# A smaller credit for filler matmuls and an earlier wait in a fused attention and gating kernel

## The edit

The score matmuls of every step name the last Silu of the gate as one of their waits, in place of waits on four PSUM evacuations in the first two steps. And the credit that a step adds takes TensorE's share of it as 3.3 N / 2.4 in place of 3 N / 2.4, where N is the number of query columns: for N = 512 the step adds 292.7 where it added 356.7.

```diff
                     sb_ = sc * NP
-                    w0 = []
-                    if u < 2:
-                        w0 += [evac_psC[2 * par], evac_psC[2 * par + 1]]
+                    w0 = [("sACT", a_gdone)]
                     if u < 4:
                         w0.append(("sACT", v_xnT[NTT - 1]))
...
                     FS["credit"] = min(CCAP, FS["credit"]
-                                       + (172.0 + 2 * N) / 1.2 - 3 * N / 2.4)
+                                       + (172.0 + 2 * N) / 1.2 - 3.3 * N / 2.4)
                     while FS["credit"] >= CHUNK:
```

## The program it belongs to

```python
xn = _layernorm(x, axis=-1)
# attention: 16 heads of 64, causal mask, output projection
q = shape_heads((xn @ wq.T + bq) * scaling)
k = shape_heads(xn @ wk.T + bk)
v = shape_heads(xn @ wv.T + bv)
scores = jnp.einsum('bhtd,bhsd->bhts', q, k)
attn = softmax(scores.astype(float32) + mask, axis=-1).astype(float16)
s = jnp.einsum('bhts,bhsd->bhtd', attn, v)      # heads put side by side
s = s @ wo.T + bo
# gate; the pooled term is folded into the weight
pooled = xn.reshape(..., 1024 // 64, 64).sum(axis=-2)
g = silu(einsum('bsd,od->bso', xn, weight) + pooled @ disha)
x = x + s * g
```

## The kernel as it stood

| what | value |
|---|---|
| time, median of 3 runs | 793.9 us (793.6 to 816.35) |
| profiled execution, its own time | 790.88 us |
| its span, slowest core (all cores) | 789.3 us (782.7 to 789.3) |
| TensorE matmul busy | 647.7 us, 82% |
| ScalarE busy | 341.6 us, 43% |
| VectorE busy | 252.1 us, 32% |
| chain that ended last, share of TensorE | 68% |

### One profiled run, no edit

The page is one execution under the profiler, slowest core; times in us unless marked ns, Lnnn a source line. Parts: engine busy times, 40 slices in busy tenths (PEclk is TensorE's granted clock), DMA queues, the critical chain, the costliest instruction groups (busy, mean ns, idle before and its releaser), DMA issues.

```text
span 789.3 us, 8788 instructions; the slowest of 8 cores (782.7 to 789.3 us)
## 1 busy us (share of the span) xinstructions
PE 647.7 (82%) x2784; PEld 238.2 (30%) x2784; DVE 252.1 (32%) x372; ACT 341.6 (43%) x387; POOL 103.4 (13%) x164
## 2 busy tenths in 40 slices
PE   0543999999999999676888959998876999888665
PEld 0433444444333444221122212232221323222212
DVE  5856644444333100122422343222114222100154
ACT  0322000000000233655377655877892878998500
POOL 0000000000000000442123311131120121221101
PEclk9999999999999999655599976999895999999858
DMA  6230410110100000311101130011002011100022
GB/s 197 89 95 31 157 54 1 53 54 19 35 1 0 1 0 1 114 29 37 41 23 41 55 93 1 27 56 40 27 8 61 20 48 34 34 7 8 14 66 94
DMA packets 25696, 34.86 MB, mean 44 GB/s; under 512 B 4898, under 2 KB 19362, under 8 KB 25652
## 3 DMA queue, kind: packets, MB, share of 16 engines
q1 hardware_dynamic: 23092, 25.91, 11.5%
q0 software_dynamic: 2560, 8.39, 2.8%
HBM read 21.63 MB, written 8.39 MB: 38 GB/s over the span
## 4 chain that ended last, share of the span: by engine, by line
PE 68%; DVE 16%; issue 5%; DMA 5%; ACT 3%; SPq 2%; DVEq 1%; POOL 0%; ACTq 0%; POOLq 0%
PE PS L345 13%; PE PS L684 12%; PE PS L645 10%; PE PS L688 8%; PE PS L370 7%; PE PS L394 7%; PE Q L505 6%; ACT PT L658 3%; DVE OddB L577 3%; DVE OddA L575 3%; DVE L L611 2%; DVE xn L233 2%; DMA xin<-x 2%; DVE st L208 1%; DVE st L210 1%
## 5 line engine op out<-in xcount | busy, mean ns | idle before, releaser
L658 ACT ACTIVATE PT<-PS,neg 128x1024 f16<-128x1024 f32 (+1 forms) x320 | 300.7, 988 | 122.3 <-PE PS L649 119.0
L667 POOL TENSOR_TENSOR PT<-PT,tri 128x256 f16<-128x256 f16 x128 | 86.0, 680 | 619.5 <-ACT PT L658 615.5
L684 PE MATMUL PS<-PT,Vp 128*65 128x512 f16 (+1 forms) x320 | 131.7, 412 | 39.9 <-DVE OddB L577 39.9
L645 PE MATMUL PS<-QT,KT 64*128 64x512 f16 (+1 forms) x320 | 123.9, 388 | 12.3 <-ACT PT L658 9.6
L688 PE MATMUL PS<-PT,Vp 128*65 128x512 f16 (+1 forms) x320 | 125.4, 392 | 0.0
L649 PE MATMUL PS<-QT,KT 64*128 64x512 f16 (+1 forms) x320 | 125.0, 391 | 0.0
L345 PE MATMUL PS<-xnT,wsb 128*128 128x512 f16 x512 | 112.0, 382 | 1.1 <-DVE QT L355 1.1
L575 DVE CAST OddA<-PS 65x512 f16<-65x512 f32 x32 | 22.0, 687 | 246.6 <-PE PS L688 212.4
L400 ACT ACT_TABLE_LOAD x1 | 1.3, 1283 | 182.5 <-PE PS L394 182.5
L505 PE MATMUL Q<-woT,AttnOT 128*128 128x512 f16 x256 | 78.6, 407 | 1.3 <-DVE AttnOT L471 1.1
L645 PEld LDWEIGHTS PS<-QT,KT 64*128 64x128 f16 x320 | 30.1, 94 | 146.4 <-issue 146.3
(11 more groups left out here) (39 smaller groups left out, 356.3 us busy)
## 6 DMA issues: line engine op xcount, KB each, us to landing
out<-esb POOLq DMA_DIRECT2D x32, 256.0 KB, 2.3
xin<-x SPq DMA_DIRECT2D x16, 256.0 KB, 4.8
wbig<-wT SPq DMA_DIRECT2D x8, 512.0 KB, 7.3
QT<-x SPq DMA_DIRECT2D x32, 128.0 KB, 2.5
wsb<-wqT SPq DMA_DIRECT2D x2, 1024.0 KB, 9.2
wsb<-wkT SPq DMA_DIRECT2D x2, 1024.0 KB, 6.9
wsb<-wvT SPq DMA_DIRECT2D x2, 1024.0 KB, 6.4
woT<-woT SPq DMA_DIRECT2D x1, 2048.0 KB, 11.2
```

Source lines behind the costliest of these rows:

```text
L645: g.matmul(PS6[:, 2 * par_ + 0, o:o + n], KT[0:64, p_, sb2:sb2 + NP], QT[0:64, p_, t + o:t + 512], start=True, stop=True),
L658: g.activation(PT[sl_][:, :, o:o + n], PS6[:, 2 * par_:2 * par_ + 2, o:o + n], AF.Exp, bias=neg2[:]), waits=we, inc="sACT")
L667: g.tensor_tensor(PT[sl_][:, :, o:o + NP], PT[sl_][:, :, o:o + NP], t, ALU.mult),
L684: S.emit("tensor", lambda g: g.matmul(psO(0, 65, 0, o, o + n), Vp[:, s_, (2 * p_) * 65:(2 * p_) * 65 + 65], PT[sl_][:, 0, o:o + n], start= ...
```

## Timing with the edit

The kernel now needs 1.7% less time.

The changed kernel takes 778.6 us against 793.75 us, medians of 10 runs each; the ratio is 0.9827, with a 95% interval of 0.9792 to 0.9862. Executions in which the cores of a die ran slower at a lower granted clock are in the medians but not in the ratio, so the change is better taken from the ratio: 13.7 us (11.0 to 16.5). The interval reaches over 0.98, so whether the gain is above 2% stays open. The profiled execution after the change took 783.8 us.

What follows compares the result with a forecast made beforehand. The prediction took TensorE as the bound engine in attention, with ScalarE's exponentials close behind. Its terms summed as 793.9 - 11 - 4 = 779 us, range 769 to 789.

Steps and rivals of the forecast that it cites:

- about eight chunks of the first block: At the end of tc=1, about eight tc=0 output-projection chunks remain; first normalising matmul near tc=2's thirteenth step, reciprocal done.
- the clock was at half after the standstill: In tc=2, TensorE idles 4.90 us at the normalising matmuls, next score at 475.15, and the clock is at 0.50 afterwards.
- the stall: Early tc=2: five steps took 16.5 us, would take 6; about 10 us saved, plus 1 us until the clock is back.
- spreading filler thinner: Attention steps: each can hide 0.15 us of filler before TensorE decides; some 30 more steps carry filler, so 4 us gained.
- the waits at the other two block ends and the drain: Other two block ends and the kernel's end: waits stay because credit is at its cap either way; the drain stays too.
- the new wait on the last Silu: Start of attention: costs nothing visible, since the first exponential stands behind that Silu on ScalarE anyway.
- the sum, 15 us: Whole kernel: 11 us and 4 us taken off 793.9 us, giving 779 us.

## Looking back

### Why the prediction was right, and where two of its terms were off

The main cause of the gain is one wait. In the old kernel TensorE stood 4.5 to 4.9 us before the first normalising matmuls of the second query block (tc=1), because they were issued as soon as the reciprocal that they need had been put on VectorE. Its clock was at half for 23.9 us around this wait, from 3 to 4 us before that reciprocal began until some 20 us after. The lower credit leaves output matmuls of the block before in the queue ahead of them, and by the time they come the reciprocal is done. In the old kernel with these matmuls held back and no other filler in their place, the time fell from 791.5 to 782.4 us, and the block with the wait from 125.8 to 117.0 us; the new kernel with the wait put back took 791.1 us, as the old one did beside it, and the gain was gone.

The other 4.4 of the block's 13.1 us came only with the leftover output matmuls in the queue: with the normalising matmuls held back and empty steps in their place, all eight cores had a second stretch of 13.7 us at the lower clock from the next pair's end on, and in the changed kernel one core of eight had such a stretch. Why that work there keeps the clock up on most cores and not on all is not shown.

Point by point:

- That about eight chunks of the first block would be left over, and that the first normalising matmul would come near the thirteenth step of the third block, was right: it came behind the fifteenth step with no wait, 3.0 us after the reciprocal's end.
- That the clock was at half after the standstill was right, but the standstill did not bring it down. The clock had fallen before, at the end of a pair of heads: the value matmuls ahead of the wait already took 0.63 us. With the normalising matmuls held back the same fall came and was over after 3.4 us. What the wait did was to keep the clock down.
- That the stall was worth 11 us (10 us of standstill and slow steps, 1 us until the clock was back) was right in kind and too small. The block's length fell by 13.1 us, from 125.75 to 112.62. The prediction counted to the thirteenth step and put the rest, until the clock is back, at 1 us; from that step's first score matmul to the one three steps on, where the clock was back, TensorE took 6.15 us before and 3.14 us after, so the rest was 3.0 us. The whole can be checked by the clock: the time at the lower clock fell from 30 to 7 us. Of those 23 us about 4.6 were the standstill, which counts in full, and the other 18.4 count half, 9.2 us, if TensorE decides; together 13.8 us, an estimate near the 13.1 measured.
- That spreading filler thinner would give another 4 us was wrong. The second and fourth blocks kept their lengths (94.9 to 94.6 us, 155.0 to 154.6), and with the lower credit only after the first 110 attention steps the kernel took 1.0024 of the old time. The idea was that a step hides 0.15 us of output matmuls under ScalarE, and that some 30 more steps would carry them. The runs show no such gain. Added up from the code's credits, the filler does reach 24 steps further in the third block and 12 in the fourth, but a step carries one chunk or none either way: in those two blocks 91 steps carry filler before and 100 after. In the second block TensorE was at the lower clock as long as before or longer (24 to 30 us before, 28 to 34 after).
- That the waits at the other two block ends and the drain would stay was right: three of four waits are left, and the part after the last reciprocal takes 39.4 us before and 39.5 us after.
- That the new wait on the last Silu costs nothing was nearly right. The first exponential began 1.3 us after that Silu's end before and 1.9 us after it now, because the first score matmul no longer overlaps with it: 0.6 us.

So the sum, 15 us, came near the measured 13.7 us (11.0 to 16.5, by the ratio) with one term 2 us too small and another 4 us too large: that these two errors are opposite is luck. The 13.1 us of the one block lie near the middle of the interval.

The Trainium skill, "TensorE: Matmul & The Clock Gate", section "Terms", puts the penalty of the clock gate at the throttled time times the share of pulses held back. For 23 us at half that is 11.5 us, an estimate by that page; the measured block got 13.1 us shorter. That rule prices the clock alone, and about 4.6 of the 23 us were a standstill, which costs its full length at any clock. The same page, section "The mechanism" of its Part 3, says that matmuls start and end in program order without reordering. The trace agrees: score matmuls whose operands were ready stood 4.90 us behind the waiting normalising matmul.

### What to carry to other kernels

On an engine that runs its instructions in order, work that fills gaps must not be issued the moment its input has been *started* on another engine. Put some steps of other work ahead of it, here seven or eight steps for a 3.3 us reciprocal; keeping a little old filler in the queue does that. Price such a standstill with what follows it: here, where 4.6 us of idle time went, 8.7 us were gained with nothing put in its place and 13.1 us with old filler there, since the time at the lower clock fell too, from 30 us to 21 and to 7 us. The two other block ends have the same wait still; holding those matmuls back as well was not tried.

### What the runs showed of the hardware

A standstill of under 3 us went with a long stretch at the lower clock. With the wait put back TensorE stood 2.80 us, then 1.01 and 1.00, and its granted clock was 0.50 from that first gap until 21 us after the reciprocal began. Where work went on after the same pair's end, the clock also fell on many cores, but was back 3 us later (with the matmuls held back: 512-column matmuls of 0.60 us at 458.8 us, 0.39 again at 462.3).

A busy TensorE did not always get its clock back that soon. The fall at a pair's end, where TensorE waits 1.1 to 1.2 us for two evacuations by VectorE, comes on some cores and not on others in the same execution, and lasts 3 us on one and 14 to 17 us on another. In the changed kernel core 1 alone had a long one, after the first pair of tc=2; its stretches:

```profile
480.00:490.00 10.00, 9.76 (x30) 2.20 (x30) 3.53 (x6) 5.92 (x7) 2.00 (x3) 0.62 0.42 118
490.00:500.00 10.00, 9.83 (x29) 2.24 (x28) 2.34 (x4) 5.64 (x6) 0.67 (x1) 0.52 0.00 0
```

TensorE is shown busy 9.76 and 9.83 of 10 us there, at mean clocks of 0.62 and 0.52. That core's span was 782.3 us against 768.9 to 773.2 on the others, and it alone set the time of the execution. What decides between a short and a long fall, these runs don't tell.
